# Two of four masked query copies read the unmasked copy in SBUF; separate semaphores for their readers

## The diff under test

VectorE makes copies 2 and 3 from `Qu` (bias already added) with one multiplication in place of an addition and a multiplication on the bank. It waits for `Qu` alone, and for the `prob` matmuls two groups back. ScalarE's second masked copy now frees the bank, VectorE's counts up `s_qm`; `prob` waits for both, and ScalarE waits for VectorE's reading of `Qu` before it writes the next.

```diff
@@ prob (TensorE)
                 w.wait_ge(*emptied("qproj", s))
+                w.wait_ge(s_qm, s + 1)
@@ qproj (ScalarE)
                 if s > 0:
                     w.wait_ge(*filled("score", s - 1, 7))
+                    w.wait_ge(s_qm, s)
                 e.activation(Qu[:, :], bank[uses["qproj", s, 0][0]][:, :], ACT.Identity, bias=xbq[:, 0:1]).then_inc(s_qu, 1)
                 for g_ in two:
                     m = e.activation(Qm[p][:, tile(g_, 512)], bank[uses["qproj", s, 0][0]][:, :], ACT.Identity, scale=hm[:, g_:g_ + 1], bias=bqm[:, g_:g_ + 1])
-                m.then_inc(s_qm, 1)
+                m.then_inc(emptied("qproj", s)[0], 1)
@@ qproj (VectorE)
                 p = s % 2
-                bk = bank[uses["qproj", s, 0][0]]
-                w.wait_ge(s_qm, s + 1)
+                if s > 1:
+                    w.wait_ge(*filled("prob", s - 2, 7))
+                w.wait_ge(s_qu, s + 1)
                 for g_ in (2, 3):
-                    m = e.tensor_scalar(Qm[p][:, tile(g_, 512)], bk[:, :], xbq[:, 0:1], hm[:, g_:g_ + 1], ALU.add, ALU.mult)
-                m.then_inc(emptied("qproj", s)[0], 1)
+                    m = e.tensor_scalar(Qm[p][:, tile(g_, 512)], Qu[:, :], hm[:, g_:g_ + 1], None, ALU.mult)
+                m.then_inc(s_qm, 1)
```

## What the kernel has to compute

```python
Q = proj(query, Wq, bq)      # 16 heads of 8
K = proj(key, Wk, bk)
V = proj(value, Wv, bv)
scores = jnp.einsum('bhqd,bhkd->bhqk', Q, K) * sm_scale
attn = jax.nn.softmax(scores, axis=-1)
ctx = jnp.einsum('bhqk,bhkd->bhqd', attn, V)
```

## Where the time went without the edit

| what | value |
|---|---|
| median of 3 runs | 673.92 us (671.83 to 674.71) |
| the profiled execution: its time / its span | 673.73 us / 671.9 us |
| granted TensorE clock, mean | 0.992 |
| busy: PE, DVE, ACT, POOL | 646.1, 532.7, 440.6, 450.5 us |
| PE busy in the 100 us from 350 us on / DVE | 98.54 / 83.82 us |
| PE busy in the 40 us from 600 us on / DVE | 32.63 / 29.16 us |

### Profiler output for the unedited kernel

The page is one execution under the profiler, slowest core; times in us unless marked ns, Lnnn a source line. Parts: engine busy times, 40 slices in busy tenths (PEclk is TensorE's granted clock), DMA queues, the critical chain, the costliest instruction groups (busy, mean ns, idle before and its releaser), DMA issues.

```text
span 671.9 us, 30473 instructions
## 1 busy us (share of the span) xinstructions
PE 646.1 (96%) x13160; PEld 456.5 (68%) x13160; DVE 532.7 (79%) x1479; ACT 440.6 (66%) x761; POOL 450.5 (67%) x497
## 2 busy tenths in 40 slices
PE   9999999999999999999999999999999999999695
PEld 6766767766766766676676667667677666776474
DVE  1656678788888878898787888878888888777687
ACT  4546465849578584957758494875849487886362
POOL 3234134867769596777959677695977779687552
PEclk9999999999999999999999999999999999999798
DMA  8102122362452434344453536236343634431400
GB/s 335 33 18 34 36 49 53 37 109 52 88 91 50 110 51 100 50 96 83 50 114 49 98 51 114 65 51 112 66 90 50 121 50 69 70 74 35 81 34 33
DMA packets 118905, 49.53 MB, mean 74 GB/s; under 512 B 109425, under 2 KB 109810, under 8 KB 118642
## 3 DMA queue, kind: packets, MB, share of 16 engines
q1 hardware_dynamic: 118770, 47.57, 36.6%
HBM read 16.88 MB, written 4.19 MB: 31 GB/s over the span
## 4 chain that ended last, share of the span: by engine, by line
PE 77%; POOL 9%; DMA 5%; issue 3%; DVE 3%; ACT 2%; SPq 1%; POOLq 0%; DVEq 0%; ACTq 0%
PE bank L330 14%; PE bank L347 8%; PE bank L320 7%; PE bank L400 4%; PE bank L428 4%; PE bank L443 4%; DMA cT<-cs 2%; POOL gall L1104 2%; PE bank L343 2%; PE bank L270 2%; PE bank L287 2%; PE bank L511 2%; PE bank L313 2%; PE bank L272 2%; PE bank L271 2%
## 5 line engine op out<-in xcount | busy, mean ns | idle before, releaser
L330 PEld LDWEIGHTS bank<-Mh,GT 128*32 128x32 f32 x4096 | 110.6, 110 | 25.9 <-issue 20.0
L330 PE MATMUL bank<-Mh,GT 128*32 128x128 f32 x4096 | 126.9, 274 | 1.4 <-issue 1.0
L897 DVE TENSOR_REDUCE mx<-bank 128x8 f32<-128x512 f32 x128 | 78.2, 682 | 13.8 <-PE bank L400 13.6
L1104 POOL TENSOR_TENSOR gall<-gall,lnr 128x512 f32<-128x512 f32 x56 | 71.1, 1281 | 16.8 <-DVE st L867 16.8
L846 DVE COPY GT<-bank 128x512 f32<-128x512 f32 x76 | 49.7, 687 | 35.4 <-PE bank L330 19.9
L662 ACT ACTIVATE PT<-bank 128x512 f32<-128x512 f32 x128 | 64.7, 621 | 10.7 <-PE bank L428 10.7
L1062 POOL TENSOR_TENSOR rstd<-ve,mhalf 128x4 f32<-128x4 f32 x64 | 66.5, 1039 | 5.3
L347 PE MATMUL bank<-Cb,qT 128*64 128x128 f32 x1024 | 66.8, 273 | 0.0
L320 PE MATMUL bank<-kp,xs 64*128 64x512 f32 x256 | 64.3, 617 | 0.0
L1109 POOL TENSOR_TENSOR gs<-gall,gs 128x512 f16<-128x512 f32 x56 | 64.0, 1162 | 0.1
L549 ACT ACTIVATE Mrow<-bank 64x128 f16<-64x128 f32 x16 | 4.3, 271 | 86.3 <-PE bank L409 86.3
(11 more groups left out here) (196 smaller groups left out, 1672.2 us busy)
## 6 DMA issues: line engine op xcount, KB each, us to landing
xT<-in_xT SPq DMA_DIRECT2D x16, 256.0 KB, 3.0
xs<-in_x_nat SPq DMA_DIRECT2D x16, 256.0 KB, 3.8
cxT<-in_cxT SPq DMA_DIRECT2D x16, 256.0 KB, 3.8
out_y<-yo SPq DMA_DIRECT2D x15, 256.0 KB, 2.0
Qm<-in_Wvp SPq DMA_DIRECT2D x1, 1024.0 KB, 7.2
gT<-gs SPq DMA_TRANSPOSE x56, 3.5
gall<-in_Wff SPq DMA_DIRECT2D x1, 768.0 KB, 9.9
small<-in_small SPq DMA_DIRECT2D x1, 523.0 KB, 8.4
```

Of the source, the lines that this page charges most:

```text
L330: m = e.matmul(bk[32 * j:32 * j + 32, tile(g_)], GT[b % 4][:, tile(hh, 32)], Mh[:, tile(hh)], start=True, stop=True)
L897: e.tensor_reduce(mx[s % 2][:, c0:c0 + 8], bank[uses["score", s, i][0]][:, :].rearrange("p (n k) -> p n k", k=64), AX.X, ALU.max).then_inc ...
L1104: e.tensor_tensor(g[t][:, :], g[t][:, :], lnr[:, :], ALU.mult).then_inc(s_gs, 1)
```

## Expected

TensorE was taken to set the pace in the steady part, chains through other engines only from 600 us on. Zero from the bank plus 0.9 us (of 0 to 2) from VectorE's shorter turn gave 673.0 us, range 669.3 to 676.3.

## On the chip

Slower: a run takes 0.78% more time than it did.

The changed kernel took 679.87 us (median of 6 runs, 674.24 to 681.87) against 673.93 us for the kernel before (6 runs). The ratio is 1.0078, with a 95% interval of 1.0044 to 1.0112: slower by 5.3 us. (The medians alone differ by 5.9 us; the ratio and its interval are used from here on.)

A forecast was written before the change was run, and what follows sets the result against it.

The forecast's parts named there:

- the price of a copy: VectorE's 32 masked copies: 487 ns each from SBUF in place of 803 from the bank, about 10 us less of VectorE.
- The rival: Contention in SBUF with GpSimd: each new copy 0.65 us past the old, 21 us more VectorE, 677.4 us; slower 0.11.
- the share that reaches TensorE: In the contention case, a sixth of VectorE's 21 us more reaches TensorE, for a kernel time of 677.4 us.
- A shorter turn: VectorE's 10 us less gives 0 to 2 us where a short wait of TensorE ends on it; 0.9 us taken.
- The bank's earlier release: Before the last group's second scores: TensorE's 1.8 us wait becomes a longer wait for the transfer, worth zero.
- the maxima behind the copies: Last group: VectorE's eight maxima start some 2 us earlier, but TensorE reads them only around 635 us.

## Review

### Why the prediction was wrong

The prediction was 673.0 us (669.3 to 676.3), no difference that counts; the change made the kernel slower by 0.78% (679.87 us, ratio 1.0078, 1.0044 to 1.0112).

**The cause.** VectorE's two masked copies per group, once they read SBUF in place of PSUM, and GpSimd's operations on 128x512 tiles in SBUF hold each other up. A copy took 1221 ns on the average in place of 803, 13.4 us more in all. With the copies' operation changed and every semaphore as before, the kernel took 679.54 us (ratio 1.0108, 1.0084 to 1.0131). With the changed kernel's copies reading the same tile in a pattern of 3 x 170 columns (their values are then shifted), a copy took 736 ns, GpSimd's own operation `gs` fell from 1242 back to 1164 ns, and the ratio was 0.9993 (0.9967 to 1.0020). So the collision is shown to be the cause. It reaches TensorE through VectorE's longer turn: 20.3 us more of VectorE without any collision made the kernel 8.9 us slower.

**The step that failed: the price of a copy.** The prediction priced a copy at 487 ns, 10 us less of VectorE in all, from a row with two instructions (at 23.1 and 25.6 us) beside which GpSimd was idle. In the changed kernel the copies that met an idle GpSimd did take 478 to 481 ns, but the median was 1350 ns, and VectorE had 12.6 us more. In the steady part each began while GpSimd was inside `gall` or `gs`, and ended 0.28 to 0.29 us after an operation of GpSimd had. The timeline of before already showed what was coming. At 207.80 us GpSimd was in `gall` for 1.30 us when the copies started at 208.05. And the `x` operations, whose mean of 453 ns the prediction quoted against 342, had in the same trace nine sets of four (of 32) that took 2.13 to 2.14 us, with one operation of 1.35 us in each. One of them (before, VectorE, then GpSimd):

```profile
501.92 2.14 DVE L880 TENSOR_SCALAR x<-x,mv,rstd 128x128 f32<-128x128 f32 x4
504.97 1.12 DVE L880 TENSOR_SCALAR yo<-yo,mv,rstd 128x128 f32<-128x128 f32 x4 [0.91 <-POOL rstd L1062]
```

```profile
502.17 1.28 POOL L1039 TENSOR_TENSOR x<-x,bias 128x512 f32<-128x512 f32 x1
```

The set without GpSimd's operation beside it took 1.12 us. The 1.02 us between them is most of one operation of GpSimd (1.28 us).

The Trainium skill, SBUF — State Buffer, section "Who interferes with whom", says that VectorE in a two-port mode and GpSimd share one pair of ports, which whoever issues first holds for a whole instruction, while a VectorE instruction with at most one SBUF input outside such a mode does not contend. The traces agree for the 128x512 operations: 1323 to 1387 ns in the steady part beside GpSimd's work, 802 ns from the bank and 736 ns in the odd pattern beside the same work. They don't show it for GpSimd's small `rstd` operation (128x4): 23 of VectorE's normalization operations in SBUF lay inside one and took 333 to 344 ns all the same (before, VectorE, then GpSimd):

```profile
226.75 1.11 DVE L880 TENSOR_SCALAR x<-x,mv,rstd 128x128 f32<-128x128 f32 x4
```

```profile
226.60 1.03 POOL L1062 TENSOR_TENSOR rstd<-ve,mhalf 128x4 f32<-128x4 f32 x1
```

The Trainium skill, VectorE: DVE Perf Modes, section "What auto-detection actually checks", says that the two-port mode needs outermost dimensions that are both even or equal. The pattern of 3 against one row of 510 took 736 ns where the plain one, undisturbed, took 478; that agrees.

**The rival was named but undersized: the share that reaches TensorE.** The prediction told of contention with GpSimd as the way to a slower kernel, with each copy 0.65 us longer than the old one and a sixth of that reaching TensorE, for 677.4 us, and gave "slower" 0.11. Each copy was 0.42 us longer, less than that, but 0.4 of it reached the end (5.3 of 13.4 us). The share was mis-sized: TensorE was busy 98.5 us of the 100 from 350 us on, but VectorE kept only a little ahead of it. In the group at 208 us of the kernel before, the last multiplication of `qT`, which frees a bank for the scores, ended 0.31 us before they began, and VectorE had 0.46 us of idle time between the copies and these multiplications. In the changed kernel the pair of copies grew by 1.13 us, and TensorE stood 0.32 us for that bank. The kernel before with two reductions added after the copies (20.3 us of VectorE, GpSimd not held up) took 681.24 us, 8.9 us more: 0.44 us for each microsecond of VectorE.

**A shorter turn is worth little: right.** The prediction gave 0 to 2 us for 10 us less of VectorE. With the copies cut to 484 ns in the kernel before (only 205 of 512 columns made), the ratio was 0.9980 (0.9957 to 1.0002), 1.3 us of 674. So with copies of 487 ns a time near the predicted one is likely; the change itself was not run with such copies.

**The bank's earlier release: about right in size, not in its parts.** The prediction had TensorE's 1.8 us wait at the end turn into a longer wait for a transfer, worth zero. The wait went from 1.78 to 0.21 us, but the wait for the transfer grew only from 2.62 to 2.96 us. The two together fell by 1.2 us; they also fell by 1.0 us, to 3.35 us, with only the new waits put in and the bank freed as before, so the release need not be the reason. From the first scores of the last group to the end of the span it was 46.7 us before and 46.2 us with the odd pattern, which has the earlier release too (48.2 us in the changed kernel, with its slow copies). That the maxima behind the copies would start 2 us earlier failed with the price of the copies: the last pair took 2.37 us in place of 1.53, and they started 0.5 us earlier against the first scores. The full change lost 0.8% and the operation alone 1.1%; the two intervals overlap, and no run shows whether the release makes this difference.

**The new waits.** The prediction took them as free. Put in alone, already fulfilled, they gave a ratio of 1.0045 (1.0024 to 1.0066); in the kernel with the collision taken away (the odd pattern) the change's own waits went with 0.9993 (0.9967 to 1.0020), beside a bank freed earlier and copies 67 ns shorter than those from the bank. What the waits cost stays open. They are not the main cause: without any of them the loss was 1.08%, and the change without TensorE's new wait took 678.10 us (1.0089, 1.0064 to 1.0114).

### What to carry to other kernels

Before moving a VectorE operand from PSUM to SBUF, look at what GpSimd does at that moment. A price taken from a stretch where GpSimd is idle (487 ns) can be a third of what the same operation costs beside it (1350 ns); so price it from rows of the same kind that overlap with GpSimd. An engine at 79% of the span beside one at 96% can matter in one direction only: here a microsecond more of VectorE cost 0.44 us (8.9 us for 20.3), and a microsecond less gave about 0.13 us (1.3 us for 10.3, with an interval of 0 to 2.9 us).

### What the runs showed of the hardware

- The collision costs both sides. With VectorE's copies between them, two `gs` of GpSimd took 2.68 us in place of 2.31, and GpSimd's busy time rose by 5.0 us.
- The pattern of the read decides it: the same multiplication on the same tile took 736 ns when it read 510 columns as 3 x 170, and was not disturbed (733 to 746 ns for all 32); as one row of 512 it took 478 ns alone and 1350 ns (median) beside GpSimd.
- Not every operation of GpSimd holds VectorE up: beside `rstd` (128x4, 1.0 us) VectorE's operations on 128x128 tiles kept to 333 to 344 ns.
- TensorE's waits marked "issue", for which the profile shows nothing that ended them, are not a fixed property of its instruction stream. They were 1.5 us before and 5.5 us with only VectorE's operation changed. Some of them, in the changed kernel those before the scores of 0.32 to 0.36 us, end about 0.2 us after VectorE has freed a bank. Those inside a block of matmuls, up to 0.8 us, have no semaphore to wait for. In the traces of before, of the change and of the operation alone, all 19 of these ended 1.3 to 1.6 us after a packet of 16 KB had landed in the queue that the profile calls `instruction`; that TensorE waits for its instructions there fits, but was not tested.
